# A sorted list for the extra slots, transposing DMAs for the recurrent state, and a new order

### What does this kernel compute?

```python
# 1: attention over the neighbours, 4 heads, then a projection and a layer norm
attn = where(adj == 0, NEG, q @ k.T * scale); out = softmax(attn) @ v
# 2: three recurrent layers
for i in range(3):
    m = h @ weight[i]
    aggr = A.T @ m
    h = gru_cell(aggr, h)          # gates r, z, n from aggr and h
# 3: the maximum over the first 25 neighbours of each node, then a dense layer
agg = h[first 25 neighbours].max(axis=neighbours)
out = relu(concat([h, agg]) @ W + b)
# 4: two graph convolutions with averages over the neighbours and an ELU
```

### Which lines change?

Three things change. The table of extra slots becomes one sorted list of eight keys (16 times the number of extra slots plus a number below 16 that tells the tile), largest first; both engines read a key, loop over its slots with the tile's number in a register, and stop at the first key without any. Between recurrent layers the two f16 parts with features on partitions, which the gates use already, are transposed by DMAs of SyncE's queue into `ahigh` and `alow`; the transposes on TensorE, the copies and the subtractions of these layers go. The scheduler gets new durations and offsets, and so another order.

```diff
-PERIOD, BEGIN, STEP, RECUR, LAYER = 265.5, 144.99, 2.55, 137.19, 72.84
-CHOOSE, SLOT, CONVOLVE, SLACK = 233.79, 3.84, -79.38, 0.01
-EDGE, EDGE1, RANK, TURN_EDGE = 73.23, -696.13, -7.62, 5.33
+MOST_KEY = (SLOTS - FIXED) * 2 * TILES + 2 * TILES - 1
+PERIOD, BEGIN, STEP, RECUR, LAYER = 270.44, 170.57, 1.72, 125.71, 48.72
+CHOOSE, SLOT, CONVOLVE, SLACK = 252.02, 3.22, -135.44, 0.07
+EDGE, EDGE1, RANK, TURN_EDGE = 26.36, -972.5, 33, -42.8
...
-                add("pe", 3.6, ("gather", g, l, k), ("alow", g, l, k), *([("masked", g, STEPS - 1), *both("prob_T", g, STEPS - 1), *each("edge", g)] if l == 0 else []),
+                add("pe", 3.6, ("gather", g, l, k), ("nat_low" if l else "alow", g, l, k), *([("masked", g, STEPS - 1), *both("prob_T", g, STEPS - 1), *each("edge", g)] if l == 0 else []),
...
-                drain = ("alow", g, l + 1, j) if l + 1 < LAYERS else ("x_add", g, j)
-                add("pe", 0.6, ("turn_state", *at), ("blend", *at), due=due, turns=[(f"{g}.nat{l}_{j}", "a", drain)])
                 if l + 1 < LAYERS:
-                    add("act", 0.6, ("ahigh", g, l + 1, j), ("turn_state", *at), due=due)
-                    add("dve", 0.7, ("alow", g, l + 1, j), ("ahigh", g, l + 1, j), due=due)
                     add("act", 0.65, ("state_high", g, l + 1, j), ("blend", *at), due=due)
+                    add("sp", 0.3, ("nat_high", g, l + 1, j), ("state_high", g, l + 1, j), ("gather", g, l, 1), lag=3,
+                        due=due)
                     add("dve", 0.7, ("state_low", g, l + 1, j), ("state_high", g, l + 1, j), due=due)
+                    add("sp", 0.3, ("nat_low", g, l + 1, j), ("state_low", g, l + 1, j), ("nat_high", g, l + 1, j),
+                        lag=3, due=due)
...
+                def nat_high(g, l, j):
+                    for i in range(HALVES):
+                        wait_filled(sp, f"{g}.u{l - 1}_{i}")
+                    sp.wait_ge(state_high, count(g, LAYERS, l) * HALVES + j + 1)
+                    sp.dma_start_transpose(ahigh[:, half_tiles(j), :], ahT2[:, 0, half(j)]).then_inc(parts_turned[j], 16)
+
+                def nat_low(g, l, j):
+                    sp.wait_ge(state_low, count(g, LAYERS, l) * HALVES + j + 1)
+                    sp.dma_start_transpose(alow[:, half_tiles(j), :], ahT2[:, 1, half(j)]).then_inc(parts_turned[j], 16)
...
-                        wait_drained(pe, f"{g}.nat{l - 1}_{k}")
+                        pe.wait_ge(parts_turned[k], 32 * count(g, LAYERS - 1, l))
...
-                    link(nc.vector.tensor_tensor_scan(first_f[:, :], ones16[0:1, 0:TILES], slots_all[0:1, :], 0.0,
-                                                      ALU.mult, ALU.add))
-                    nc.vector.tensor_copy(extra_i[:, :], slots_all[0:1, :]).then_inc(table_ready, 1)
-                    nc.vector.tensor_copy(more_i[:, :], first_f[:, TILES - 1:TILES]).then_inc(table_ready, 1)
-                    nc.vector.tensor_tensor(first_i[:, :], first_f[:, :], slots_all[0:1, :],
-                                            op=ALU.subtract).then_inc(table_ready, 1)
+                    link(nc.vector.scalar_tensor_tensor(keys[:, :], slots_all[0:1, :], 2.0 * TILES, slotnum[0:1, 0:TILES],
+                                                        op0=ALU.mult, op1=ALU.add))
+                    nc.vector.max(out=sorted_i[:, :], in_=keys[:, :]).then_inc(table_ready, 1)
...
                 def extra(g):
                     banks = [bank_of(f"{g}.extra{j}") for j in range(HALVES)]
                     wait_drained(dve, *(f"{g}.slot{TILES * FIXED - 1}_{j}" for j in range(HALVES)))
-                    dve.wait_ge(table_ready, 3 * (g + 1))
+                    dve.wait_ge(table_ready, g + 1)
                     for j in range(HALVES):
                         dve.sem_inc(pooled[g][j], 1)
-                    more = dve.value_load(more_i[0:1, 0:1], min_val=0, max_val=(SLOTS - FIXED) * TILES)
-                    with dve.If(more > 0):
-                        for t in range(TILES):
-                            extra_ = dve.value_load(extra_i[0:1, t:t + 1], min_val=0, max_val=SLOTS - FIXED)
-                            first_ = dve.value_load(first_i[0:1, t:t + 1], min_val=0, max_val=(SLOTS - FIXED) * TILES)
-                            with dve.If(extra_ > 0):
-                                with dve.Fori(0, extra_) as k:
...
+                    def tile_of(place, done):
+
+                        key = dve.value_load(sorted_i[0:1, place:place + 1], min_val=0, max_val=MOST_KEY)
+                        with dve.If(key > 2 * TILES - 1):
+                            tile, more = (key >> 1) & (TILES - 1), key >> 4
+                            with dve.Fori(0, more) as k:
+                                for j in range(HALVES):
+                                    dve.wait_ge(pooled[g][j], done + (k + 1))
+                                nc.vector.tensor_scalar(onehot[:, 0, 0, :], edgeT[:, bass.ds(tile, 1), :],
+                                                        slotnum[:, bass.ds(k + FIXED, 1)], None,
+                                                        op0=ALU.is_equal).then_inc(extra_ready[g], 1)
+                                for j in range(HALVES):
+                                    dve.wait_ge(picked[g][j], done + (k + 1))
+                                    nc.vector.tensor_tensor(uT[:, half(j)], uT[:, half(j)], banks[j],
+                                                            op=ALU.max).then_inc(pooled[g][j], 1)
+                            if place + 1 < TILES:
+                                tile_of(place + 1, done + more)
+                            for j in range(HALVES):
+                                dve.wait_ge(pooled[g][j], done + more + 1)
+                            dve.sem_inc(extra_over, 1)
+
+                    tile_of(0, 0)
```

More of the change, by code:

```diff
@@ L40 @@
 PAIRS = TILES * FIXED // 2
-PERIOD, BEGIN, STEP, RECUR, LAYER = 265.5, 144.99, 2.55, 137.19, 72.84
-CHOOSE, SLOT, CONVOLVE, SLACK = 233.79, 3.84, -79.38, 0.01
-EDGE, EDGE1, RANK, TURN_EDGE = 73.23, -696.13, -7.62, 5.33
[L44 to L51, removed]
+MOST_KEY = (SLOTS - FIXED) * 2 * TILES + 2 * TILES - 1
+PERIOD, BEGIN, STEP, RECUR, LAYER = 270.44, 170.57, 1.72, 125.71, 48.72
+CHOOSE, SLOT, CONVOLVE, SLACK = 252.02, 3.22, -135.44, 0.07
+EDGE, EDGE1, RANK, TURN_EDGE = 26.36, -972.5, 33, -42.8
+LATE, RAW, TABLE = 3, 4, -918.9
+OFFSETS = {"affine_a": -47.1, "affine_b": -30.2, "bias_T": -15.7, "edge_T": 144.6, "exp": 54.9, "extra": 164,
+           "gate_in": -99.7, "gather": 236.4, "masked": 11.3, "max": 12.6, "maxdeg": 22.1, "onehot": 24.7,
+           "output": 38, "prob_T": -43.8, "project": 82, "rank": 4, "rank_T": -5.9, "recip": -33.7, "scores":
+           -32.6, "shift_a": 26.4, "state_low": 9.8, "turn_a": 74.7, "turn_b": 115.6, "turn_deg": -52.3,
+           "turn_edge": 54.4, "turn_prob": -10.7, "turn_recip": -30, "values": 8.4, "weigh": 24, "x_mid": 72,
+           "y_mean": 44.1}
 RINGS = {"a": 4, "b": 3}
@@ L140, in normalise @@
         for j in halves:
-            add("dve", 1.6, (f"stats_{w}", g, j), after[j], due=due)
+            add("dve", 1.4, (f"stats_{w}", g, j), after[j], due=due)
         add("pool", 2.0, (f"rstd_{w}", g), (f"stats_{w}", g, 1), lag=LATE, due=due)
@@ L168, in begin @@
         for j in halves:
-            add("act", 1.7, ("affine_c", g, j), ("shift_c", g), due=due)
+            add("act", 1.5, ("affine_c", g, j), ("shift_c", g), due=due)
             add("pe", 0.6, ("turn_h", g, j), ("affine_c", g, j), ("idents", 0), due=due, turns=[(f"{g}.hxT{j}", "a", ("hx_T", g, j))])
@@ L195, in attend @@
                     add("sp", 0.6, ("raw", g, t), ("barred", g, t - 2), lag=RAW, due=due)
-                add("dve", 0.75, ("barred", g, t), ("raw", g, t),
+                add("dve", 0.7, ("barred", g, t), ("raw", g, t),
                     *(each("turn_edge", g - 1) if t >= 2 else [("edge", g - 1, t)]), due=due)
             start = [*both("v_keep", g), *both("x_add", g - 1), *(("stack", g, i) for i in heads)]
-            add("pe", 0.54, ("scores", g, s), *(start if s == 0 else [("masked", g, s - 1)]), due=due)
-            add("dve", 1.2, ("masked", g, s), ("scores", g, s), ("barred", g, t), ("turn_prob", g, s - WINDOWS, 1), due=due)
-            add("act", 1.2, ("exp", g, s), ("masked", g, s), due=due)
+            add("pe", 0.51, ("scores", g, s), *(start if s == 0 else [("masked", g, s - 1)]), due=due)
+            add("dve", 1.18, ("masked", g, s), ("scores", g, s), ("barred", g, t), ("turn_prob", g, s - WINDOWS, 1), due=due)
+            add("act", 1.17, ("exp", g, s), ("masked", g, s), due=due)
             for j in halves:
-                add("pe", 0.53, ("turn_prob", g, s, j), ("exp", g, s), ("prob_T", g, s - 1, j), due=due)
-                add("act", 0.54, ("prob_T", g, s, j), ("turn_prob", g, s, j), ("weigh", g, (s - RING) // HEADS, 1),
+                add("pe", 0.49, ("turn_prob", g, s, j), ("exp", g, s), ("prob_T", g, s - 1, j), due=due)
```

(79 more changed lines are left out.)

2 lines of the change are left out of this document (1 added, 1 removed).

### What did one profiled run look like?

The page is one execution under the profiler, slowest core; times in us unless marked ns, Lnnn a source line. Parts: engine busy times, 40 slices in busy tenths (PEclk is TensorE's granted clock), DMA queues, the critical chain, the costliest instruction groups (busy, mean ns, idle before and its releaser), DMA issues.

```text
span 1973.1 us, 38965 instructions
## 1 busy us (share of the span) xinstructions
PE 1721.6 (87%) x13881; PEld 977.6 (50%) x13881; DVE 1548.6 (78%) x3307; ACT 1228.4 (62%) x2257; POOL 432.9 (22%) x432
## 2 busy tenths in 40 slices
PE   2787799899987899899998789999998999898757
PEld 1553356355653456455663456545663556544114
DVE  3554699778987689887988589887998789785963
ACT  2884688368954589457874479556893688545102
POOL 5311011104410143102510035101521034101400
PEclk8898899999999899999999899999999999899988
DMA  7300310024100241004300142003400221000200
GB/s 226 94 2 11 96 45 2 11 46 138 54 12 1 54 141 43 12 2 128 108 2 11 41 128 69 2 12 86 129 23 11 44 97 55 1 1 1 86 1 11
DMA packets 55558, 100.68 MB, mean 51 GB/s; under 512 B 4800, under 2 KB 30656, under 8 KB 55360
## 3 DMA queue, kind: packets, MB, share of 16 engines
q1 hardware_dynamic: 55360, 98.07, 17.1%
HBM read 77.08 MB, written 4.19 MB: 41 GB/s over the span
## 4 chain that ended last, share of the span: by engine, by line
PE 57%; issue 14%; DVE 13%; ACT 6%; DMA 4%; POOL 4%; DVEq 2%; SPq 1%; POOLq 0%; ACTq 0%
PE AB L988 8%; PE G L1109 7%; PE AB L1050 7%; PE G L924 6%; PE G L1110 6%; PE AB L924 4%; PE O L1002 4%; DVE uT L1455 4%; PE AB L978 4%; DMA raw<-in_adj_dram 3%; POOL edge L712 3%; ACT masked L775 1%; ACT edgeT L846 1%; DVE masked L1297 1%; PE G L1179 1%
## 5 line engine op out<-in xcount | busy, mean ns | idle before, releaser
L1455 DVE TENSOR_TENSOR uT<-uT,G 128x512 f32<-128x512 f32 x752 | 500.8, 678 | 46.3 <-PE G L1110 44.5
L1109 PE MATMUL G<-onehot,high 128*128 128x512 f16 x776 | 303.4, 391 | 92.8 <-DVE uT L1455 64.8
L775 ACT ACTIVATE masked<-masked,negmax 128x1024 f32<-128x1024 f32 x256 | 296.0, 1156 | 59.5 <-DVE negmax L1297 57.6
L988 PE MATMUL AB<-ident,masked 128*128 128x128 f32 x2048 | 314.5, 277 | 18.4 <-ACT probT L786 11.1
L786 ACT ACTIVATE probT<-AB 128x512 f32<-128x512 f32 x512 | 304.0, 600 | 36.8 <-PE AB L988 30.8
L988 PEld LDWEIGHTS AB<-ident,masked 128*128 128x128 f32 x2048 | 245.9, 142 | 118.4 <-issue 35.4
L1110 PE MATMUL G<-onehot,low 128*128 128x512 f16 x776 | 303.1, 391 | 0.0
L712 POOL TENSOR_SCALAR edge<-raw 128x1024 uint8<-128x1024 int32 x64 | 239.1, 3736 | 236.7 <-DMA raw<-in_adj_dram 186.5
L1297 DVE CUSTOM_DVE_ANT_0 masked<-AB,edge 128x1024 f32<-128x1024 f32 x192 | 233.8, 1218 | 21.0 <-PE AB L988 16.8
L978 PE MATMUL AB<-stack 128*128 128x512 f16 x512 | 157.1, 389 | 40.3 <-DVE negmax L1297 29.9
L1109 PEld LDWEIGHTS G<-onehot,high 128*128 128x128 f16 x776 | 76.7, 99 | 220.7 <-issue 125.1
(11 more groups left out here) (181 smaller groups left out, 2717.5 us busy)
## 6 DMA issues: line engine op xcount, KB each, us to landing
raw<-in_adj_dram SPq DMA_DIRECT2D x128, 512.0 KB, 3.7
stack<-probT SPq DMA_DIRECT2D x128, 128.0 KB, 2.5
ah<-in_x_dram SPq DMA_DIRECT2D x8, 512.0 KB, 4.1
ax<-in_x_dram SPq DMA_DIRECT2D x8, 512.0 KB, 4.2
out_dram<-hc SPq DMA_DIRECT2D x8, 512.0 KB, 6.7
rows<-in_rows_dram SPq DMA_DIRECT2D x1, 320.0 KB, 4.7
probT<-in_wihT_dram SPq DMA_DIRECT2D x1, 192.0 KB, 4.6
probT<-in_whhT_dram SPq DMA_DIRECT2D x1, 192.0 KB, 4.6
```

What stands on the lines that cost most here:

```text
L775: nc.scalar.activation(masked[:, s % WINDOWS, :], masked[:, s % WINDOWS, :], ACT.Exp, scale=-1.0, bias=negmax[:, s:s + 1], accum_out=rowsu ...
L988: last = nc.tensor.transpose(PT[:, j, t * P:(t + 1) * P], masked[:, s % WINDOWS, m * P:(m + 1) * P], ident[:, :])
L1109: nc.tensor.matmul(bank, high[:, t, :], hot[:, half(j)], start=True, stop=False)
L1455: nc.vector.tensor_tensor(uT[:, half(j)], uT[:, half(j)], wait_filled(dve, turn), op=ALU.max).then_inc(empty(turn), 1)
```

### What were the times without the change?

| what | value |
|---|---|
| median of 3 runs | 1977.23 us (1974.93 to 1981.75) |
| the profiled execution | 1974.87 us, its span 1973.1 us, mean granted clock 0.961 |
| TensorE busy | 1721.6 us, 87% of the span |
| VectorE busy | 1548.6 us, 78% |
| ScalarE busy | 1228.4 us, 62% |
| GpSimd busy | 432.9 us, 22% |
| chain that ended last | PE 57%, issue 14%, DVE 13%, ACT 6%, DMA 4%, POOL 4% |

### What was predicted before the run?

TensorE was taken to bound the kernel where work is plentiful, instruction handling in the extra stage. 1977 - 27 (list) - 8 (saved work) + 8 (DMA waits) = 1950 us, range 1922 to 1985 us.

### Faster or slower?

The edit cost 2.7% of the run time.

| kernel | median | against the kernel before, with its 95% interval |
|---|---|---|
| before | 1976.08 us (4 runs) | |
| with the change | 2030.82 us (2027.99 to 2031.24, 4 runs) | 1.0274 [1.025, 1.0298] |

The account below looks back on a forecast made before the run.

Parts of the forecast that it names:

- the sorted list: Extra stage: some six tiles of 1.41 us and about 1 us more fall away, 9 us in each of three graphs, 27 us.
- the engines' saved work: Between recurrent layers: 14 us of TensorE and 22 us of VectorE removed, of which perhaps 8 us shows.
- waits on the transposing DMAs: Layer changes: transfers of 3 to 5 us, mostly filled by other work; 0.5 us shows at each of 16, 8 us.
- the new order: Stage order of the engines' lists: counted as zero, give or take 10 us.
- net zero: Transposing DMAs between recurrent layers: 8 us gained from saved engine work, 8 us lost to waits.
- The way to the other side: Layer changes: DMA of some 10 us or delayed mask loads; 3 to 4 us each, about 55 us, 1995 us; slower 0.13.

### Why was the prediction wrong?

The forecast was 1950 us, as the sum of 27 us less for the sorted list, 8 us less for the engines' saved work, 8 us more for waits on the transposing DMAs, and nothing for the new order, give or take 10 us. Measured were 2030.82 us.

Two terms failed. With the sorted list alone, in the order before, the kernel took 1950.75 us; with the transposing DMAs added, still in the order before, 1990.25 us; in the new order, 2030.82 us. So the DMAs, forecast as net zero, cost 39.5 us there, and the new order, forecast as zero, 40.6 us more.

**The main cause is the new order of the stages.** "The new order I count as zero, give or take 10 us" is the step that failed. It was a change of every engine's list, and I had priced only what the diff removes and adds. Its 40.6 us are a net: in the new order TensorE waits 1.0 us for the DMAs where it waited 39.5 us, so what the order costs elsewhere is nearer to 79 us (an estimate, 40.6 + 38.5). It does not need the DMAs: with TensorE's transposes kept and the new durations and offsets alone added to the list, the kernel took 2039.12 us against 1950.75 us, although in an order of its own again.

**Where the order loses: shown in part.** Against the kernel with list and DMAs in the order before, attention grew by 25.6 us over eight graphs and the stretch from the last scores to the second gather by 48.1 us over seven, while the rest of the recurrent layers won 29.2 us. Some of the 48.1 us is work moved there: 2632 matmuls start in it instead of 2335. Behind the last scores GpSimd's maximum over partitions holds its queue for about 12.5 us (5.56 + 0.38 + 6.60 us), and the new order puts five reciprocal deviations behind it where three stood. Moving the maximum behind all of them gave 67.7 us in the new order and 44.3 us in the order before, so some 23 to 30 us of the order's loss are at this place, an estimate, as the second was timed without the DMAs and beside slightly faster runs of the kernel before. Moving it by two stages only, to its old neighbours, gave 18 us. Putting the first half of the first gather into TensorE's idle time behind the last scores gave 7 us (2023.58 us), so that idle time is not what costs. The 25 us in attention are the same in every kernel with the new numbers (879.8 to 882.6 us against 853.0 to 857.1 us), with or without DMAs and wherever the two maxima stand. They are no added work: fewer matmuls start in attention than with list and DMAs in the order before (7820 against 8015). Their cause stays open: a wait of 29.3 us for the slot counts was there, and with that wait down to 1.7 us attention took 880.3 us as before.

**The clock goes the same way.** TensorE had 128 matmuls fewer and was busy 22 us longer, while the granted clock stood at its lower level for 217 us instead of 156 us. In attention alone it was 76 us, against 36 us with list and DMAs in the order before. With the maximum moved behind the deviations, the whole kernel had 149 us of it in the new order, and in the order before 84 us instead of 140 us. In the stretch after the wait for the slot counts, in which TensorE had been busy 6.03 of 8.5 us, the granted clock was 0.74. What the clock costs by itself was not tried, so it is not separated here from the waits that go with it.

**The sorted list: right.** I expected six tiles' register work of 1.41 us each and 1 us more to fall away in three of the eight graphs, 27 us. With the list alone the kernel took 1950.75 us against 1977.59 us of its runs of before, 26.8 us less, and the three stages with extra slots became 9.9, 10.9 and 7.9 us shorter.

**The transposing DMAs: net zero was wrong in the order before, and in the new one they have no clean price.** I had estimated 3 to 5 us for a transfer, 0.5 us of which would show at each of 16 layer changes, and 8 us of gain from the engines' saved work. A transfer lands in 2.4 us, as the ordinary 128 KB one in 2.5 us. The Trainium skill, Advanced Engine Details and Errata, section X-Bar Transpose (TRN2), says that such DMAs are as fast as regular ones, and the traces agree. The transfer was shorter than estimated, but the overlap was wrong: the 0.5 us for a layer change were 2.5 us in the order before. TensorE waited 39.5 us for them in all, where it had waited 2.4 us for the subtraction in the kernel before, and the kernel was 39.5 us slower than with the list alone. So of the freed 14 us of TensorE and 22 us of VectorE no gain shows there. Where the DMAs and the low part stand in that list was my choice; an earlier place in the order before was not tried, and would move part of the 39.5 us to the price of the new order. In the new order TensorE waits 1.0 us for them, and the kernel with DMAs is 8.3 us faster than the one scheduled by the same numbers with TensorE's transposes. The order of that one differs, and 35 us of its time lie behind the last graph's last scores (310.8 against 275.9 us), so the 8.3 us are not the DMAs' own.

**The way to the other side** that I named was DMAs of some 10 us, or mask loads held up behind them, showing 55 us and 1995 us (by its own terms 1997). The DMAs took 2.4 us and the mask loads landed in 3.8 us against 3.7 us before, so its cause was not there, and it left out the order. That the kernel came out 55 us slower, the number named there, is coincidence: 26.8 us less for the list, 39.5 us more for DMAs that the order before could not hide, and 40.6 us more for the new order.

### What carries over to other kernels?

When a diff changes durations or offsets of a scheduler, every engine's list changes: look at the lists around the longest stall (what stands behind it, what each other engine still has ahead of it), and give the order a range of its own: here it cost 40.6 us net in one comparison and 88.4 us in another, against a give or take of 10 us. Test the parts of such a change with the stage order held fixed, since a DMA that costs 39.5 us in one order costs 1.0 us of waiting in another. And a stage that no one needs soon but that blocks its queue for 12.5 us belongs behind the ones that others wait for: moving it gave 44 us in the order before, more than the 26.8 us of the sorted list.

### What did the runs show of the hardware?

- A maximum over partitions on GpSimd shows as 0.38 to 0.40 us in the trace (0.7 to 0.9 us in three calls), and GpSimd is idle beside it at each of its 32 calls in the kernels before and after: 5.7 to 8.6 us ahead of it and 6.6 to 7.8 us behind it. The part ahead can pass unseen: in the order before, the slot counts' maximum had idled 7.50 us and then started 0.13 us after its input was ready (917.67, 917.80 us).
- A DMA that transposes a 128 x 512 f16 half within SBUF lands in 2.3 us at least and 2.4 us in the median; its issue occupies SyncE's queue for 1.19 us in the median (list and DMAs in the order before).
- On VectorE, reading two counts and branching past a tile without extra slots costs 1.41 us (635.03 to 636.44 us in the kernel before).
